# Side work dealt out over the 32 tiles of a batch, queries and keys projected half a batch ahead, new start and end of the last stage

**Profile.** One profiled execution on the slowest core, in us unless ns is written; L12 is line 12 of the kernel. 1 busy time (PEld: TensorE's weight loads), 2 busy tenths in 40 slices (PEclk: granted clock), 3 DMA queues, 4 the chain that ended last, 5 costly groups with the idle time before them and its releaser, 6 DMA issues.

```text
span 2526.6 us, 46862 instructions
## 1 busy us (share of the span) xinstructions
PE 1980.3 (78%) x11274; PEld 1229.3 (49%) x11274; DVE 2293.3 (91%) x8626; ACT 1772.5 (70%) x3621; POOL 1938.0 (77%) x3050
## 2 busy tenths in 40 slices
PE   4775757888887888888888788888878888888885
PEld 2222235555555555555555555555555555555553
DVE  4664869999999999999999999999999999999992
ACT  2443647777777877777778777777777777777774
POOL 6632558788888888888888888878888878888883
PEclk8888979999999999999999999999999999999997
DMA  1001000000000000000000000000000000000000
GB/s 36 15 4 29 22 5 3 8 7 3 13 2 13 2 13 2 13 2 13 2 13 2 10 2 13 2 2 13 2 13 2 13 2 13 2 13 2 11 1 13
DMA packets 30640, 21.94 MB, mean 9 GB/s; under 512 B 14293, under 2 KB 27227, under 8 KB 30587
## 3 DMA queue, kind: packets, MB, share of 16 engines
q1 hardware_dynamic: 26966, 18.49, 2.9%
q0 software_dynamic: 2048, 2.10, 0.4%
q10 hardware_dynamic: 1573, 0.75, 0.1%
HBM read 14.96 MB, written 2.10 MB: 7 GB/s over the span
## 4 chain that ended last, share of the span: by engine, by line
DVE 62%; issue 11%; POOL 8%; PE 3%; ACT 2%; DVEq 1%; POOLq 0%; SPq 0%; DMA 0%; ACTq 0%
DVE c_largest L1568 16%; DVE c_left L1566 15%; DVE c_left_lesser L1558 7%; DVE c_greater L1529 7%; DVE c_greater L1556 6%; DVE c_greater L1560 6%; DVE c_largest L1570 5%; POOL c_masked L1490 2%; POOL c_lesser L1409 2%; POOL c_scores L1395 1%; PE c_ps_o L1089 1%; POOL c_shift L1483 1%; POOL c_rstd L1460 1%; PE c_ps_s L1070 1%; POOL c_h L1447 0%
## 5 line engine op out<-in xcount | busy, mean ns | idle before, releaser
L1089 PE MATMUL c_ps_o<-c_expT,c_vals 128*33 128x128 f32 x5120 | 662.6, 277 | 343.9 <-ACT c_expT L1273 341.8
L1089 PEld LDWEIGHTS c_ps_o<-c_expT,c_vals 128*33 128x33 f32 x5120 | 522.4, 111 | 588.9 <-ACT c_expT L1273 570.2
L1490 POOL TENSOR_TENSOR c_masked<-c_scores,c_masked 128x516 f32<-128x516 f32 x512 | 655.7, 1281 | 107.3 <-ACT c_masked L1263 100.7
L1263 ACT ACTIVATE c_masked<-c_scores,c_shift 128x516 f32<-128x516 f32 x512 | 371.2, 725 | 417.2 <-POOL c_shift L1483 414.6
L1070 PE MATMUL c_ps_s<-c_kT,c_qT 128*128 128x512 f32 x1024 | 549.8, 620 | 13.1 <-ACT c_kT L1235 13.1
L1566 DVE MATCH_REPLACE8 c_left<-c_largest,c_left 128x274 f32<-128x274 f32 x1024 | 434.4, 424 | 0.0
L1568 DVE MAX8 c_largest<-c_left 128x8 f32<-128x274 f32 x1024 | 433.6, 423 | 0.0
L1409 POOL TENSOR_TENSOR c_lesser<-c_both,c_greater 128x258 int32<-128x258 int32 x512 | 375.6, 734 | 52.7 <-DVE c_greater L1529 2.4
L1268 ACT ACTIVATE c_masked<-c_masked,c_shift 128x516 f32<-128x516 f32 x512 | 370.5, 724 | 58.1 <-POOL c_masked L1490 55.9
L1401 POOL TENSOR_TENSOR c_both<-c_scores 128x258 int32<-128x258 int32 x512 | 344.9, 674 | 42.7
L1273 ACT ACTIVATE c_expT<-c_ps_t 128x640 f32<-128x640 f32 x512 | 357.0, 697 | 13.7 <-PE c_ps_t L1079 13.2
(11 more groups left out here) (191 smaller groups left out, 2615.8 us busy)
## 6 DMA issues: line engine op xcount, KB each, us to landing
c_w_routed<-in_w_routed SPq DMA_DIRECT2D x64, 129.0 KB, 2.1
c_x_in<-normedT SPq DMA_DIRECT2D x32, 128.0 KB, 2.3
e_w<-in_w_experts SPq DMA_DIRECT2D x32, 97.0 KB, 1.9
c_vals<-mem_v SPq DMA_DIRECT2D x128, 0.5 KB
out<-c_result SPq DMA_DIRECT2D x16, 128.0 KB, 2.0
hidden<-in_table,token_ids POOLq DMA_INDIRECT x64, 2.5
beta<-in_betas ACTq DMA_DIRECT2D x1, 256.0 KB
gamma<-in_gammas SPq DMA_DIRECT2D x1, 256.0 KB
```

Of the source, the lines that this page charges most:

```text
L1089: last = nc.tensor.matmul(ps_o[0:HV, j * P:(j + 1) * P], vals[u][:, c, :], expT[j % 2][:, c, :], start=(c == 0), stop=(c == T))
L1263: nc.scalar.activation(masked[j % 2][:, :], scores[u][:, j, :], ACT.Relu, scale=-STEEP, bias=shift[:, j, 1:2]).then_inc(dropped, 1)
L1490: nc.gpsimd.tensor_tensor(masked[j % 2][:, :], scores[u][:, j, :], masked[j % 2][:, :], ALU.subtract) \
```

**Starting point.**

| what | value |
|---|---|
| median of 3 runs | 2526.56 us |
| profiled execution: its own time, its span | 2528.41 us, 2526.6 us |
| busy: VectorE (DVE) | 2293.3 us, 91% |
| busy: TensorE (PE), ScalarE (ACT), GpSimd (POOL) | 78%, 70%, 77% |
| VectorE busy in 680 to 820 us | 137.24 of 140.00 us |
| VectorE busy in 2500 to 2527 us | 0.00 of 27.00 us |
| granted TensorE clock, 680 to 820 / 2500 to 2527 us | 0.99 / 0.53 |
| chain of work that ended last | DVE 62%, issue 11%, POOL 8%, PE 3%, ACT 2% |

**Reference program.**

```python
h = _L0_tok_ref(x, L0_tok_W)
h = h + _L0_attn_ref(_layernorm(h), ...)
h = h + _L0_ffn_ref(_layernorm(h), ...)
# L1_attn, B, N, DIM = 16, 512, 64; H, HD, M = 8, 32, 4
qkv = (x @ w_qkv + b_qkv).reshape(b, n, 3, h, hd).transpose(2, 0, 3, 1, 4)
k, v = concatenate([k, mem_k]), concatenate([v, mem_v])
scores = einsum('bhnd,bhsd->bhns', q, k) * hd ** (-0.5) * scale
scores = where(diag, neg, scores)
vk = top_k(scores, 32)[0][..., -1:]
attn = softmax(where(scores < vk, neg, scores))
h = h + (einsum('bhns,bhsd->bhnd', attn, v) as rows) @ w_proj + b_proj
# L1_ffn on layernorm(h), 2 layers, one expert of 16 for each 64 tokens
g = relu(flat @ Wi.T + bi)
for l in range(2):
    g = relu(g @ Ws[l].T + bs[l] + g @ Wr[l, e].T + br[l, e] + g)
h = h + g @ Wo.T + bo
```

**Patch.** The side work of a batch is given by tile number (0 to 31) instead of (head, tile), in smaller pieces. Queries get a buffer for each of the 8 heads and keys two buffers; both are projected through `ps_f` from `normedT` itself, half a batch ahead, one copy a tile. A row of ones is set in `normedT` in the setup; buffers of the last phase that need zeros or ones lie in `room` and are set in the expert phase. The first tiles of the last phase are ordered anew, and the last batch's side work is a new sequence in two halves of two tiles.

```diff
@@ setup, vector
             nc.vector.memset(t["normedT"][D:P, :], 0.0).then_inc(scaled, 1)
+            dve.wait_ge(scaled, 1)
+            nc.vector.memset(t["normedT"][D:D + 1, :], 1.0).then_inc(ones_set, 1)
+            dve.wait_ge(ones_set, 1)
             dve.wait_ge(loaded, 16 * len(loads))
@@ expert phase, vector, ahead of dve.wait_ge(ready, 1); gates(0, 0, 1)
+            for i in range(H):
+                nc.vector.memset(t["qT"][i][:, :], 0.0)
+            nc.vector.memset(t["xT"][D:P, :], 0.0)
+            for u in range(2):
+                nc.vector.memset(t["vals"][u][:, :, :], 0.0).then_inc(vals_cleared, 1)
...
@@ attention1_ffn
-        qT, kT = [sb(f"qT{i}", [P, S]) for i in range(4)], sb("kT", [P, S])
+        qT, kT = t["qT"], sb2("kT", [P, S])
@@ tensor
-            def project(b, c):
...
+            def project_queries(b, c):
+                pe.wait_ge(q_sb, b * 2 + c)
+                pe.wait_ge(k_sb, b * 2 + c)
+                nc.tensor.matmul(ps_f[:, :], t["w_q"][:, c * 4 * HD:(c + 1) * 4 * HD], t["normedT"][0:D + 1, bass.ds(b * S, S)],
+                                 start=True, stop=True).then_inc(q_ps, 1)
+            def project_keys(b, c):
+                pe.wait_ge(q_sb, b * 2 + c + 1)
+                nc.tensor.matmul(ps_f[:, :], t["w_k"][:, c * 4 * HD:(c + 1) * 4 * HD], t["normedT"][0:D + 1, bass.ds(b * S, S)],
+                                 start=True, stop=True).then_inc(k_ps, 1)
...
             def ffn_step(f, at):
-                if at == (1, 2): / (2, 0) / (2, 2) / (4, 2) / (5, 0) / (5, 2) / (6, 0) / (6, 2) / (7, 0)
+                if at == 7: / 8 / 10 / 23 / 24 / 25 / 26 / 27 / 28
...
+            def side(b, at, first, last):
+                if at == 0:        project_queries(b, 1)
+                elif at == 4:      project_keys(b, 1)
+                elif at == 12 and not last:  project_queries(b + 1, 0)
+                elif at == 21 and not last:  project_keys(b + 1, 0)
+                elif at == 30:     turn_attended(b, 0)
...
-            pe.wait_ge(made, 1)
             pe.sem_inc(pv_done, O_CREDIT)
-            project(0, 0)
+            project_first()
@@ scalar
-            def copy_qk(b, c):
...
             def ffn_step(f, at):
-                if at == (1, 3): / (2, 1) / (2, 3) / (3, 1) / (3, 3) / (4, 1) / (4, 3) / (5, 1) / (5, 3) / (6, 1) / (6, 3) / (7, 1)
+                if at == 8: / 9 / 11 / 14, 15 / 17, 18 / 22 / 24 / 25 / 26 / 27 / 28 / 29
...
+            def side(b, at, first, last):
+                if at in (1, 2, 3, 4):       copy_queries(b, 1, at - 1)
+                elif at == 5:                copy_keys(b, 1)
+                elif at in (13, 16, 19, 20) and not last:  copy_queries(b + 1, 0, (13, 16, 19, 20).index(at))
+                elif at == 22 and not last:  copy_keys(b + 1, 0)
+                elif at == 31:               copy_attendedT(b, 0)
@@ gpsimd
-                if at == (1, 0): scale_heads x2 / (1, 1) x2 / (1, 2) add_shared / (1, 3) / (2, 0) / (2, 1) / (3, 0) h + hidden
+                if at in (3, 4, 5, 6): scale_head / (8, 9, 10, 11, 14, 15, 17, 18): half an add_shared / (12, 13): half of h + hidden
-                elif at == (3, 2): neg_mean / (4, 0): var_eps, rstd, shift_n / (7, 2): result + h
+                elif at == 16: neg_mean / 19: var_eps / 20: rstd / 21: shift_n / (30, 31): half of result + h
-                if at == (5, 0): scale_heads(b, 0, 0) / (5, 1): scale_heads(b, 0, 1)
+                if at in (19, 21, 22, 23): scale_head(b, 0, (19, 21, 22, 23).index(at))
...
             for j in range(T):
                 exclude_self(0, 0, j)
+                if 0 < j < T - 1:
+                    take_greater(0, j - 1)
                 add_halves(0, 0, j)
-            for j in range(T - 1):
-                take_greater(0, j)
+            take_greater(0, T - 2)
@@ the end, on each engine: ffn_step(B - 1, at) for all at becomes last_ffn(); on vector:
+            def last_ffn():
...
+                behind(nc.vector.reciprocal(inv[:, 3:4, :], sums_of[:, 3:4, :]))
+                scale(3)
...
+                for k in range(2):
+                    tiles = slice(2 * k, 2 * k + 2)
+                    dve.wait_ge(half_ps[k], 2)
+                    behind(nc.vector.tensor_tensor(h[:, tiles, :], ends[k][1][:, 0:2 * D].rearrange("p (j d) -> p j d", j=2),
+                                                   h_in[:, tiles, :], ALU.add))
+                    for j in half_tiles[k]:
+                        last = nc.vector.bn_stats(stats[:, j, :], h[:, j, :])
...
+                for k in range(2):
+                    dve.wait_ge(half_ps[k], 7)
+                    nc.vector.tensor_tensor(result[:, tiles, :], ends[k][0][:, 0:2 * D].rearrange("p (j d) -> p j d", j=2),
+                                            h_out[:, tiles, :], ALU.add).then_inc(half_result, 1)
@@ the end, on tensor: the products now have tokens as output rows
+                    for j in half_tiles[k]:
+                        for c in range(2):
+                            last = nc.tensor.matmul(ends[k][1][:, j % 2 * D:(j % 2 + 1) * D],
+                                                    attendedT[c][:, j * P:(j + 1) * P], t["w_proj"][:, c, :],
+                                                    start=(c == 0), stop=(c == 1))
...
```

More of the change, by code:

```diff
@@ L67, in tower @@
         t["room"] = sb("room", [P, 4 * T * S + 2 * P])
+        t["qT"] = [t["room"][:, i * S:(i + 1) * S] for i in range(H)]
+        t["xT"] = t["room"][:, 8 * S:9 * S]
+        t["vals"] = [t["room"][:, 9 * S + u * (T + 1) * HV:9 * S + (u + 1) * (T + 1) * HV]
+                     .rearrange("p (c d) -> p c d", c=T + 1) for u in range(2)]
         t["ident"] = sb("ident", [P, P])
@@ L860, in _ @@
             nc.vector.tensor_scalar(pair[:, :], pair[:, :], inv[:, :], None, ALU.mult).then_inc(gate_made, 1)
+            for i in range(H):
[3 more added lines that the diff above has]
+                nc.vector.memset(t["vals"][u][:, :, :], 0.0).then_inc(vals_cleared, 1)
+            dve.wait_ge(vals_cleared, 2)
+            for u in range(2):
+                nc.vector.memset(t["vals"][u][:, 0:T, HD:HV], 1.0)
+                nc.vector.memset(t["vals"][u][0:M, T, HD:HV], 1.0)
             dve.sem_inc(r_ready, 1)
@@ L959, in attention1_ffn @@
         yT, outT = sb("yT", [D, S]), sb("outT", [D, S])
-        xT, g = sb("xT", [P, S]), [sb(f"g{l}", [P, S]) for l in range(3)]
+        h_in, h_out = sb("h_in", [P, T, D]), sb("h_out", [P, T, D])
+        stats, mean_var = sb("stats", [P, T, 6]), sb("mean_var", [P, T, 2])
+        xT, g = t["xT"], [sb(f"g{l}", [P, S]) for l in range(3)]
         ps_f = ps("ps_f", S)
@@ L989, in attention1_ffn @@
         block = ctx.enter_context(nc.Block())
-        FOUR = 4 * T + 2
+        ends = [(ps_s[k], ps_t_both[:, k * S:(k + 1) * S], (ps_o, ps_v)[k]) for k in range(2)]
+        half_cols = [slice(k * 2 * P, (k + 1) * 2 * P) for k in range(2)]
+        half_tiles = [(0, 1), (2, 3)]
         O_CREDIT, S_CREDIT = 2 * T, 2
         def score_use(b, hh, j):
-            return (b * 2 + hh // 4) * FOUR + 2 + hh % 4 * T + j
+            return (b * H + hh) * T + j
         @block.sync
@@ L1163, in side @@
+            def side(b, at, first, last):
                 if not first:
                     ffn_step(b - 1, at)
-                if at == (7, 2):
+                if at == 0:
+                    if not first:
+                        pe.wait_ge(aT_sb[0], b)
+                        pe.sem_inc(gate["pe"], 1)
+                    project_queries(b, 1)
+                elif at == 4:
+                    project_keys(b, 1)
+                elif at == 12 and not last:
+                    if not first:
+                        pe.wait_ge(y_sb, b)
+                        pe.sem_inc(gate["pe"], 1)
+                    project_queries(b + 1, 0)
+                elif at == 21 and not last:
+                    project_keys(b + 1, 0)
+                elif at == 30:
@@ L1174, in head @@
                 first_batch, first = first, first and hh == 0
+                last_batch = last
                 ahead = not (last and hh >= H - 2)
@@ L1183, in head @@
                 turn_over(n, 0)
-                side(b, (hh, 0), first_batch)
+                side(b, hh * T, first_batch, last_batch)
                 for j in range(1, T):
@@ L1213, in _ @@
                 score(0, 0, j)
+            pe.wait_ge(made, 2)
             for hh in range(H):
@@ L1222, in _, with copy_queries, copy_keys @@
             queries_first(NH - 1).then_inc(v_ps, 1)
-            for at in itertools.product(range(H), range(T)):
-                ffn_step(B - 1, at)
+            last_ffn()
         @block.scalar
         def _(act):
-            def copy_qk(b, c):
[L1229 to L1235, removed]
+            def copy_queries(b, c, i):
+                ours = slice(i * HD, (i + 1) * HD)
+                act.wait_ge(q_ps, b * 2 + c + 1)
```

(48 more changed lines are left out.)

306 lines of the change are left out of this document (203 added, 103 removed).

**Forecast.** The prediction took VectorE to set the time in the attention stage, with steps ahead of and behind it also counting. Its sum was 2526.6 - 27 - 7 + 4 - 16 = 2480.6, so 2481 us, range 2466 to 2499.

**Outcome.** Change in run time: -2.8%.

The changed kernel takes 2457.51 us (median of 4 runs, 2457.06 to 2460.68) against 2527.55 us before in the same job: a ratio of 0.9721, interval [0.9703, 0.9739], 70 us less. The forecast was 2481 us, at most 2499 and at least 2466.

The account below looks back on a forecast made before the run.

Parts of the forecast that it names:

- the term for the stage: Attention stage: spreading lumps over tiles and per-head query buffers take about 27 of VectorE's 39 us waiting for masked scores.
- Hardly any idle time: Attention stage: VectorE sets the time with one max8/match_replace chain per tile, 512 tiles, and hardly ever idles.
- The lumps as the cause of the waits: Attention stage: lumps on ScalarE, TensorE and GpSimd delay the next head's scores; VectorE waits 39.1 us in 49 waits.
- the other lump that the forecast named: Attention stage: two head scalings in one tile, said to delay the next head's scores; no separate size given.
- The start of the last phase: Ahead of the stage: memsets move into the 7.27 us expert-weight wait, first tile's subtraction is pulled forward; about -7 us.
- The setup: Setup: new row of ones takes 6.88 us, ending at about 16.5, with some 3 us behind it; about +4 us.
- The end: Behind the stage: 32 us of single steps alternating between engines shrink to about 16 in two halves; -16 us.
- The feared slowdown: Tiles 24 to 28: side steps delay TensorE, VectorE waits some 6 us more a batch, 2570 us; slower 0.04.

**Why the prediction was right in direction and too small in size.**

Two terms for this part: the stage runs from the first to the last max8 of the last phase, and the pair maximum is the tensor_tensor with which VectorE takes the larger of each two scores of a tile; pair 16 is that of tile 16 of a batch.

**Main cause.** The kernel got 70 us faster, and 48.5 of the 71.1 us between the spans lie in the attention stage, where VectorE is the bound (busy 2094.2 of 2139.3 us before). There side work came in lumps. These made the masked scores late that VectorE waits for, and GpSimd's operations lay under more of the pair maxima, which then ran long. The change cut the lumps up: VectorE's idle time in the stage fell by 26 us and its busy time by 22.4. Undone one at a time: with only the queries and keys projected and copied in one place again the kernel took 2494.18 us, 36.7 more than as changed. With GpSimd's work in whole pieces again, but not in tiles 19 to 23, it took 2483.96, 26.5 more. With those tiles filled too, with the three layer-norm steps together in tile 19, it took 2509.17, 51.7 more, and with that and the projections 2540.08, 82.6 more. The last has a stage of 2174.0 us, longer than the 2139.3 of the kernel before. It differs from that by the tiles of TensorE's and ScalarE's side steps and by the tile of the layer-norm steps (19 for 16); which of them costs was not tried.

**The step that failed** is the term for the stage: "about 27 of the 39 us", where 48.5 were won. It took only VectorE's idle time as what could be won. The idle time before the pair maxima fell nearly as forecast, by 22.0 us (39.1 to 17.1), and 3.9 us of waits right behind pair 21 went too, which the forecast did not count. What was left out above all is busy time: the pair maximum, with two inputs in SBUF, takes 0.41 us alone, but 0.52 to 0.74 us in the mean when a GpSimd operation on scores, heads, weights or results is under way at its start. Pair maxima longer than 0.44 us went from 147 to 84 of 512, and the busy time of all from 237.6 to 220.1 us. "Hardly any idle time" was true and the wrong question: a bounding engine that is 98% busy can still be busy with blocked operations. The group's mean of 464 ns beside a median of 409 in the trace pointed to it before the change. The Trainium skill, SBUF — State Buffer, "Who interferes with whom", says that a VectorE instruction with two SBUF inputs and a GpSimd instruction that reads SBUF exclude each other; the trace agrees for these operations, and all sizes here are from the traces. No run took this blocking away by itself: that it is a cost of its own rests on the two traces, not on an experiment.

**The lumps as the cause of the waits** were right for the copies. Five copies in a row held ScalarE for 2.95 us, GpSimd then stood 1.94 us and VectorE 0.77, in every batch at pair 16 (16 times, 12.9 us). As changed no wait is left there, and with the projections in one place they come back (16 times, 12.0 us). They were not right for the other lump that the forecast named, two head scalings in a tile: no wait of the kernel before stands behind one, and they show in longer pair maxima instead (62, 0.52 us in the mean). The waits at pair 21 (15 times, 7.8 us) stand behind the three layer-norm steps that GpSimd did in one tile. In the kernel before, GpSimd's last two of these, ScalarE's wait behind them, and VectorE's:

```profile
684.45 1.05 POOL L1460 TENSOR_TENSOR c_rstd<-c_var_eps,minus_half 128x4 f32<-128x4 f32 x1 [0.18 <-POOL c_var_eps L1456]
685.68 0.20 POOL L1464 TENSOR_TENSOR c_shift_n<-c_neg_mean,c_rstd 128x4 f32<-128x4 f32 x1 [0.18 <-POOL c_rstd L1460]
```

```profile
686.06 0.72 ACT L1263 ACTIVATE c_masked<-c_scores,c_shift 128x516 f32<-128x516 f32 x1 [2.51 <-POOL c_shift L1483]
```

```profile
688.42 0.43 DVE L1529 TENSOR_TENSOR c_greater<-c_scores 128x258 f32<-128x258 f32 x1 [0.53 <-POOL c_scores L1395]
```

**The start of the last phase** (forecast -7) was nearly right: from its first VectorE operation to the first max8 it is 8.5 us shorter. The memsets that moved took 5.5 us of the wait for expert weights, which shrank from 7.27 to 1.62 us, so they cost nothing.

**The setup**, where a row of ones is now set (forecast +4), was right in kind and short in size: the next phase starts 5.85 us later (22.25 for 16.40), of which 4.4 are left where the last phase starts. With a single memset for all rows the kernel took 2451.40 us, 6.1 less. The row of ones is set not from 9.6 us on, where the memset of 64 rows ends, but from 11.37, when the last weights have landed. Why it waits for that is open: nothing in the program asks for it.

**The end** (forecast -16), the last batch's side work in a new sequence, was nearly right: -18.5 us in the traces. With the old end alone put back the kernel took 17.0 us more, in a single run.

**The feared slowdown** by the five neighbouring side tiles, 24 to 28, did not occur in the changed kernel: waits at pair 28 are 4.4 us, in five batches, and at pair 0 12.7 us (15.6 before). The five waits at pair 28 come with a fall of TensorE's clock: each stands behind a stretch of 3.4 us in which the granted clock was 0.50, and batches without such a stretch have none. The forecast had no term for the clock. With GpSimd's work in whole pieces and the layer-norm steps in tile 19 there were 32 such stretches in the stage, for 7 as changed, and 18.5 of 43.8 us of the waits before pair maxima began within 8 us of the start of one. So part of what that kernel lost comes with the lower clock; how much of it was not separated. With the projections in one place as well the waits at pair 0 were 41.7 us, none of them behind such a stretch.

**What to carry to other kernels.**

Where one engine is over 90% busy, look not only at its idle time but also at the spread of its durations, above all of operations with two SBUF inputs beside a busy GpSimd: here a mean of 464 ns against a median of 409 pointed to the blocking. Side work in an in-order pipeline must fit into the slack of each tile (here a tile lasts 4 us); a lump of 3 us on one engine reached VectorE two engines on. Before a wait is put down to the work beside it, compare the granted clock of batches with the wait and without it. When a part of a change is undone alone, its cost can exceed what the whole change won (51.7 us against 48.5 of the stage), as it lands beside work that has moved; check that the part really goes back to where it was.

**What the runs showed of the hardware.**

- In the kernel before, 182 pair maxima started under a GpSimd tensor_tensor on scores, weights, heads or results. 175 of them ended 0.28 us after that operation; the other seven started within 0.07 us of its start and took 0.40 to 0.41 us, as if VectorE had been first. The other way round, GpSimd's additions of halves that started during a pair maximum took 0.88 us in the mean (68 cases), the others 0.64 (444).
- A reciprocal square root of GpSimd (pow on 128x4, 1.05 us long) under way did not lengthen a pair maximum: 15 cases of the changed kernel, mean 0.40 us.
- With TensorE's granted clock at 0.50 two products of scores took 1.92 us, at full clock 1.02. In the changed kernel TensorE stood 2.2 us at the same place, shortly before pair 27, in 14 batches; the clock fell behind it in five.
- A memset of one partition by 8192 took as long as one of 64 partitions: 6.88 us both.
- A wait costs more than its idle time: records of successive VectorE operations overlap by some 0.08 us (675.10 + 0.43 against 675.45), which is lost where one waits. With GpSimd's work in whole pieces, idle time before the pair maxima of more than 0.15 us grew by 26.7 us (17.1 to 43.8), and 6.4 us more lay in 82 gaps too short for the list of waits; the overlap lost at these gaps comes on top.
- In the changed end the load of the last batch's expert weights and GpSimd's additions lie on the chain, ahead of the small layer-norm steps; in the kernel before they do not. A shorter way was not tried. The chain that ended last:

```profile
2437.14 2.02 DMA c_w_routed<-in_w_routed
2439.23 3.17 POOL c_w_routed L1554 x8
...
2442.70 0.71 POOL c_rstd L1615
```
